# Attention and an FFN with ternary weights: ternary blocks moved between stages, the means' matmul one tile later, and the FFN's maxima in pieces of 128 tokens

**Profile.** One profiled execution on the slowest core, in us unless ns is written; L12 is line 12 of the kernel. 1 busy time (PEld: TensorE's weight loads), 2 busy tenths in 40 slices (PEclk: granted clock), 3 DMA queues, 4 the chain that ended last, 5 costly groups with the idle time before them and its releaser, 6 DMA issues.

```text
span 2045.3 us, 28196 instructions; the slowest of 8 cores (2038.8 to 2045.3 us)
## 1 busy us (share of the span) xinstructions
PE 1869.1 (91%) x8836; PEld 842.4 (41%) x8836; DVE 1344.4 (66%) x1966; ACT 1059.6 (52%) x1431; POOL 618.4 (30%) x628
## 2 busy tenths in 40 slices
PE   6999999989998989899965898998989989899898
PEld 2444444434444444444522343443434434344343
DVE  2237474655667575784596787777867778777692
ACT  4326363531605134061553857848577585766851
POOL 4001101001010010101351744717357273562720
PEclk9999999998999999999987999999999999999999
DMA  9974747454445454557010011011110111101012
GB/s 139 172 184 132 218 134 221 128 156 125 132 137 147 126 158 110 177 137 222 6 41 32 21 42 62 22 41 42 49 55 21 42 42 59 45 21 49 34 42 83
DMA packets 108100, 194.87 MB, mean 95 GB/s; under 512 B 20912, under 2 KB 49584, under 8 KB 106928
## 3 DMA queue, kind: packets, MB, share of 16 engines
q1 hardware_dynamic: 90416, 125.95, 20.6%
q0 software_dynamic: 17536, 67.12, 13.7%
HBM read 167.87 MB, written 50.33 MB: 107 GB/s over the span
## 4 chain that ended last, share of the span: by engine, by line
PE 48%; DVE 17%; issue 11%; ACT 9%; another core or an unknown queue 6%; POOL 5%; DMA 3%; DVEq 1%; POOLq 0%; ACTq 0%; SPq 0%
PE pA L486 16%; PE pB L874 16%; PE pA L802 10%; PE pB L653 4%; DVE Z L735 3%; ACT X L679 3%; DVE X L701 2%; POOL R L712 2%; POOL R L716 2%; ACT R L730 2%; DVE X L663 2%; ACT Z L691 2%; ACT R L686 2%; DMA w2T_sc<-X 1%
## 5 line engine op out<-in xcount | busy, mean ns | idle before, releaser
L653 PE MATMUL pB<-xT_sb,R 128*128 128x512 bf16 x2048 | 492.7, 390 | 73.7 <-DVE X L663 72.5
L874 PE MATMUL pB<-xT_sb,R 128*128 128x512 bf16 x2048 | 458.2, 385 | 44.7 <-ACT R L882 25.6
L802 PE MATMUL pA<-R 128*128 128x512 fp8e4 x2048 | 474.6, 381 | 4.7 <-ACT R L791 4.7
L486 PE MATMUL pA<-R 128*128 128x512 bf16 x1984 | 444.4, 381 | 1.3 <-DVE Z L401 0.8
L712 POOL TENSOR_TENSOR R<-X,R 128x512 f32<-128x512 f32 x240 | 312.5, 1303 | 334.6 <-DVE X L701 304.7
L653 PEld LDWEIGHTS pB<-xT_sb,R 128*128 128x128 fp8e4 x2048 | 199.9, 100 | 341.3 <-issue 127.6
L882 ACT ACTIVATE R<-pB 128x512 bf16<-128x512 f32 x256 | 152.6, 596 | 335.2 <-PE pB L874 334.8
L874 PEld LDWEIGHTS pB<-xT_sb,R 128*128 128x128 bf16 x2048 | 200.5, 99 | 292.4 <-issue 64.2
L802 PEld LDWEIGHTS pA<-R 128*128 128x128 bf16 x2048 | 201.4, 98 | 253.4 <-issue 19.1
L486 PEld LDWEIGHTS pA<-R 128*128 128x128 bf16 x1984 | 194.4, 99 | 234.7 <-issue 8.9
L679 ACT ACTIVATE X<-X,cwb_sb 128x512 f32<-128x512 f32 x256 | 206.5, 806 | 141.5 <-DVE X L663 133.5
(11 more groups left out here) (97 smaller groups left out, 1075.0 us busy)
## 6 DMA issues: line engine op xcount, KB each, us to landing
X<-w1T SPq DMA_DIRECT2D x128, 256.0 KB, 3.7
X<-w2T SPq DMA_DIRECT2D x128, 256.0 KB, 3.7
Z<-x POOLq DMA_DIRECT2D x32, 512.0 KB, 4.7
y_sc<-Z POOLq DMA_DIRECT2D x32, 512.0 KB, 4.1
Z<-y_sc SPq DMA_DIRECT2D x32, 512.0 KB, 3.3
out<-Z SPq DMA_DIRECT2D x32, 512.0 KB, 2.7
xT_sb<-xT POOLq DMA_DIRECT2D x8, 1024.0 KB, 11.6
R<-kT POOLq DMA_DIRECT2D x16, 512.0 KB, 38.0
```

Of the source, the lines that this page charges most:

```text
L486: O("tensor", lambda t: t.matmul(dst, g_sb[:, k * TA + 128 * tt:k * TA + 128 * (tt + 1)], V_sb[:, k * D + dw * h:k * D + dw * (h + 1)], st ...
L653: O("tensor", lambda t, c=c, j=j, lo=lo: t.matmul(pB[:, lo:lo + TA], W1T[:, j * H + 128 * c:j * H + 128 * (c + 1)], yqTw[:, j * TA:(j + 1) ...
L802: O("tensor", lambda t, k=k, h=h, tt=tt, pr=pr: t.matmul(pA[:, 1024 * pr + 512 * h:1024 * pr + 512 * (h + 1)], hq[:, TA * k + 128 * tt:TA ...
L874: O("tensor", lambda t, ss=ss, j=j, lo=lo: t.matmul(pB[:, lo:lo + TA], KT[:, kcol(ss, j):kcol(ss, j) + 128], xT_sb[:, j * TA:(j + 1) * TA] ...
```

**Timings so far.**

| what | value |
|---|---|
| time, median of 3 runs | 2047.94 us (2047.64 to 2049.47) |
| profiled execution, its own time | 2046.89 us |
| its span on the slowest core (core 7) | 2045.3 us |
| TensorE busy | 1869.1 us, 91% |
| VectorE busy | 1344.4 us, 66% |
| ScalarE busy | 1059.6 us, 52% |
| GpSimd busy | 618.4 us, 30% |
| maxima over eight chunks and half a window (line 735) | x64, 2286 ns each on average |
| middle tap on ScalarE (line 691) in the window from 1245 us | 0.70 to 0.72 us each |
| the same tap on VectorE (line 701) | x151, 1018 ns each on average |

**Computes.**

```python
# attention over learned key and value tokens, then an FFN, each with a residual and a layer norm
scores = einsum('bld,sd->bls', x, key_tokens)          # 4096 key tokens, D = 1024
g = gelu(scores)
w = g / norm(g, axis=-1) * sqrt(4096)
x = layernorm(x + einsum('bls,sv->blv', w, value_tokens))
def act_quant(x):                                       # 8 bits, by each token's largest magnitude
    s = 127 / max(abs(x), axis=-1); return clip(round(x * s), -128, 127) / s
def weight_quant(w):                                    # -1, 0 or 1, by the mean magnitude of the whole matrix
    s = 1 / mean(abs(w)); return clip(round(w * s), -1, 1) / s
h = einsum('bsd,hd->bsh', act_quant(x), weight_quant(w1))     # hidden 4096
h = silu(depthwise_conv1d(h, conv_w, conv_b))                 # 3 taps over the tokens
x = layernorm(x + einsum('bsd,hd->bsh', act_quant(h), weight_quant(w2)))
```

**Modification.** The totals of the means stay where they were, and their matmul follows three steps of `wstep` later. Behind a batch's last value tile 4 ternary blocks are issued in place of 8, and in the score loop three units in four take one in place of about five in eight. In the FFN the middle tap of chunks 1, 3 and 5 goes from ScalarE and GpSimd to VectorE; each chunk from the seventh on takes a step of the second matmul, and 7 steps in place of 14 stand behind the loop; the maxima of eight chunks are taken in four pieces of 128 tokens beside four successive chunks (from chunks 12, 20 and 28) in place of two of 256; the steps of the second layer norm start at chunk 0.

```diff
@@ -317,14 +317,17 @@
             wst["free"][b] = sums_ok[1] = sc.cur("ve")
         issue_wload()
 
-    def mean_finalize():
+    def sums_total():
         O("vector", lambda v: v.reduce_sum(wtot[:, 0:1], wsum[:, 0:nU1], axis=AX.X),
           W(*sums_ok), "ve")
         O("vector", lambda v: v.reduce_sum(wtot[:, 1:2], wsum[:, nU1:nU1 + nU2], axis=AX.X),
           W(*sums_ok), "ve")
+        wst["tot_ok"] = sc.cur("ve")
+
+    def mean_finalize():
         O("tensor", lambda t: t.matmul(pC[:, 8:10], ones_sq[:], wtot[:],
                                        start=True, stop=True),
-          W(sc.cur("ve"), consts_ok, last["pC"]), "pe")
+          W(wst["tot_ok"], consts_ok, last["pC"]), "pe")
         O("vector", lambda v: v.tensor_scalar(wtot[:], pC[:, 8:10], 1.0 / (H * D), 1e-5,
                                               ALU.mult, ALU.max), W(sc.cur("pe")), "ve")
         last["pC"] = sc.cur("ve")
@@ -353,12 +356,18 @@
 
     means = list(range(nU))
     terns = list(range(nU, 2 * nU))
+    pause = []
 
     def wstep(n, on_act=False):
         for _ in range(n):
             if means:
                 mean_unit(means.pop(0), on_act)
                 if not means:
+                    sums_total()
+                    pause[:] = [None] * 3
+            elif pause:
+                pause.pop()
+                if not pause:
                     mean_finalize()
             elif terns:
                 tern_unit(terns.pop(0))
@@ -669,7 +678,7 @@
             fr[f"S{w % 2}"] = sc.cur("ve")
 
     def tap_mid(c):
-        return win[0] > 0 and c % 2 == 1 and c < h32 - 2
+        return win[0] > 0 and c % 2 == 1 and 6 <= c < h32 - 2
 
     def all_vector(c):
         return c >= h32 - 2
@@ -897,7 +906,7 @@
             sq_free[b] = acc_ok
             if later:
                 later.pop(0)()
-            elif i > 0 and (means or ss % 2 or ss % 8 == 0 or i == nA - 1):
+            elif i > 0 and (means or ss % 4 != 2 or i == nA - 1):
                 wstep(1)
             if ss % 8 == 5 and pend_yq:
                 emit_yq(*pend_yq.pop(0))
@@ -954,7 +963,7 @@
             steps = ln1(n, tt, zb, pA[:, 512 * b0:512 * b0 + D],
                         ((pA_free, b0), (pA_free, b0 + 1)), mm_ok, rl2_ok)
             if tt == nT - 1 and i + 1 < nA:
-                wstep(8, True)
+                wstep(8 if means else 4, True)
                 later += steps
                 continue
             for q, step in enumerate(steps):
@@ -1037,7 +1046,7 @@
         for c in range(h32):
             if c < 4:
                 take(mm, 8)
-            elif c >= 6 and c % 4 != 3:
+            elif c >= 6:
                 take(mm, 1)
             m3(w1, c)
             if first and c < 16:
@@ -1051,19 +1060,19 @@
             if first:
                 handover(c)
             else:
-                if c in (12, 20, 28):
-                    part_max(c - 12, 8, 0, TA // 2, runmax if c == 12 else pm)
-                if c in (13, 21):
-                    part_max(c - 13, 8, TA // 2, TA, runmax if c == 13 else pm)
-                    if c > 13:
-                        join_max(w1)
+
+                o, q = divmod(c - 12, 8)
+                if c >= 12 and q < 4:
+                    part_max(8 * o, 8, 128 * q, 128 * q + 128, pm if o else runmax)
+                if c == 24:
+                    join_max(w1)
             if c % 2 == 1 and halves:
                 quant(w, 1, halves.pop(0))
             if c == 9 and not first and w1 + 1 < nW:
                 s_ready = s_prep_a(w1 + 1, diag)
             if c == 12 and not first and w1 + 1 < nW:
                 s_prep_b(w1 + 1, s_ready, diag)
-            if not first and 2 <= c < 28:
+            if not first and c < 28:
                 step_due()
 
         silu(w1, 28, 2)
@@ -1072,7 +1081,7 @@
         silu(w1, 30, 2)
         if w1 + 1 < nW:
             load_window(w1 + 1)
-        take(mm, 14)
+        take(mm, 7)
         step_due()
         if first:
 
@@ -1090,7 +1099,6 @@
             part_max(28, 4, 0, TA, pm0)
             join_max(0)
         else:
-            part_max(16, 8, TA // 2, TA, pm)
             join_max(w1)
             part_max(24, 4, 0, TA, pm)
             join_max(w1)
```

**Predicted.** Most of the kernel was taken as bound by TensorE, so its stops count: 2047.9 - 12.5 (means) - 24 (ternary blocks) - 25 (FFN) = 1986 us, between 1970 and 2014; faster by over 0.2%: 0.92.

**Effect.** Faster: a run takes 3.0% less time than it did.

The changed kernel takes 1988.74 us, the median of four runs, against 2048.70 us before. One run of each kernel (2161.28 and 2256.17 us) and some runs of the experiments were disturbed, with one die at a lower clock, and all times behind this sentence are of the other runs: here 1983.70, 1985.92 and 1991.57 us, against 2047.64, 2047.94 and 2049.47 us before. The ratio is 0.9701, with a 95% interval of 0.9668 to 0.9733: faster by 3.0%. The prediction was 1986 us, in a range of 1970 to 2014 us.

A forecast was written before the change was run, and what follows sets the result against it.

The forecast's parts named there:

- The means' matmul one value tile later: Attention half: TensorE meets finished totals, removing the 10.2 us wait and the slow stretch behind it; gain about 12.5 us.
- Four ternary blocks ahead of a batch's first sum in place of eight: Score blocks: the sum comes some 6 us earlier, covering TensorE's 5.19 us stop; 4 x 7 = 28 us in four batches.
- The price of the blocks left over when the last scores end: End of the last batch: about five left-over blocks delay weight loads; 4 us taken off, also for more score-loop blocks.
- The FFN's windows: FFN: shorter TensorE stops, less a longer wait at the transposes; 3.5 us a window, seven windows, about 25 us.
- Maxima half as long delay an evacuation less: FFN window: VectorE's maxima, 2.29 us each before, are halved and delay evacuations less; no separate size given.
- One maximum leaves the tail: FFN window: one maximum fewer behind the loop, counted as a gain; no separate size given.
- Three taps taken from ScalarE: FFN window: the change at three chunks frees ScalarE of about 2.1 us, counted as a gain.
- The cover of the seven matmul steps lost from the tail: FFN window's tail: seven matmul pairs leave, about 3 us of cover, so the wait at the transposes grows.
- The stop of 4.24 us near chunk 12: Steady FFN window: TensorE's stop with slow matmuls behind it, named first among what the FFN change would shorten.
- The way to the other side: Weights held up over 10 us, windows' tails outgrowing loop gains (6 us in seven), score stops only moved; slower: 0.04.

**Why the time came out as predicted, and which terms did not.**

The time was right, at 1986 us predicted and 1988.74 us measured, but that it came so close is luck: of the sum's four terms two were wrong, by some 14 and 10 us in opposite directions. The main cause of the gain: TensorE no longer stands still behind VectorE's long pieces of work. Two places carry it, about alike. In the attention half fewer ternary blocks stand ahead of the first sum of squares and the means' matmul meets totals that are done (-41.5 us). In the FFN's windows the maxima come in shorter pieces, with one fewer behind the loop (-35.3 us); with the maxima alone put back as before the kernel took 2023.24 us and a window 125.6 us, as long as before the change. Against the gain stand 18 us lost between the halves.

- **The means' matmul one value tile later, forecast to gain 12.5 us: right.** Its wait of 10.2 us is gone and the 32 matmuls behind it take 7.07 us in place of 9.47. That is 10.2 + 2.4 = 12.6 us.
- **Four ternary blocks ahead of a batch's first sum in place of eight, forecast to gain 4 x 7 = 28 us in four batches: right.** Together with the means the trace gives 41.5 us, against 12.5 + 28 = 40.5 us forecast. TensorE's waits in the score blocks fell from 25.6 to 5.0 us over the span; the rest are the matmuls behind each stop, of which the first eight took 3.54 us and now take 1.89.
- **The price of the blocks left over when the last scores end, taken as 4 us: wrong, it is 18 us on the slowest cores, 16 on the average of all eight.** The prediction saw that some five left-over blocks delay the weight loads. The step that failed is the price: what stands behind these loads was not followed. Six blocks are made after VectorE's last sum; the FFN's loads start 15.9 us behind the end of the scores in place of 0.3. TensorE then waits 3.96 us for the tokens' scales, whose preparation stands behind the blocks on VectorE, and 9.63 us for the tokens at the windows' borders, whose small loads stand last in the queue behind 9 MB of weights and tokens; slow matmuls follow. Before, these small loads had all landed 46 us after the first of the FFN's loads began, and TensorE came to them 47.8 us after it, so a delay of more than 2 us had to show. In the changed kernel, and with a block in every unit of the last batch but one, TensorE could go on 48.4 and 47.6 us after the first load. With the blocks spread over seven score units in eight the wait was gone, and from the last scores to the FFN's second matmul it took 178.9 us in place of 199.1, against 180.6 before. Most of that came back as a longer score loop: the whole kernel took 1979.57 us, some 6 us less than the changed one.
- **The FFN's windows, forecast to gain 3.5 us each: right in direction, 5.0 us measured, and for partly other reasons.** Three reasons and one cost had been named.
  - Maxima half as long delay an evacuation less: right, and the larger part. With pieces of 256 tokens, all inside the loop, and all else as changed, a window took 123.2 us in place of 120.4, and stops of 1.5 to 1.6 us came back where the pieces stand. VectorE had less work in it then, 97.8 us in place of 101.0.
  - One maximum leaves the tail (the work behind the loop): right. With it put back as well, a window took 125.6 us, as long as before the change (125.3), and the whole kernel 2023.24 us. Of these last 2.4 us some 1.6 are longer stops (10.2 us in a window in place of 8.6), 1.0 of them before the transposes (3.61 us in place of 2.58); the rest are slow matmuls behind them.
  - Three taps taken from ScalarE were counted as a gain: wrong beside the short maxima. With these taps alone back on ScalarE and GpSimd a window was 1.1 us shorter, at 119.3 us, and the kernel took 1975.84 and 1978.40 us. The step that failed was to count the 2.1 us freed on ScalarE (1.8 measured) and not the price of three taps on VectorE. VectorE, which does the evacuations, got 3.4 us more work in a window (100.99 in place of 97.60 us busy), and TensorE's stop near the seventh chunk grew from 0.20 to 1.53 us.
  - The cover of the seven matmul steps lost from the tail was counted as a cost of about 3 us: wrong, the moved steps cost 0.3 us. With the steps as before a window took 120.1 us; the wait before the transposes was gone, but the stops inside the loop of one window were 5.5 us in place of 3.7. TensorE waits about as long in either place (5.5 and 5.8 us in all).
  - The stop of 4.24 us near chunk 12, which the prediction named first, was not where the gain lay. It stayed away with the taps alone put back (the longest stop in the loop was then 0.86 us), and also with the maxima alone put back, where the window was none the shorter for it. In the kernel before, VectorE waited 1.28 and 1.15 us for ScalarE there and then took a maximum of 2.29 us ahead of the evacuation that ended the stop; changing either the maxima or the rest broke it up.
- **The way to the other side, near 2060 us,** supposed that the left-over blocks delay the weights by over 10 us, which they did, and that each window's tail grows by more than the loop gains, which it did not: the wait before the transposes grew by 0.6 us a window.

What was not run: the maxima alone on the kernel before, without the moved taps and steps and the earlier layer norm. That they would bring the whole 5 us by themselves is argued from putting the others back one by one, not shown; and the earlier start of the layer norm's steps was never put back alone. The means' matmul and the four blocks were not put back one at a time either: how their 41.5 us divide is read from the timelines.

**What to carry to other kernels.**

Where one engine evacuates for another that is nearly full, the length of its single pieces of work counts as much as their sum: cut what is not urgent into shorter pieces, spread them, and take it out of the stretch in which everybody waits for it. When work is moved away from one place, follow the last piece to where it now ends, and everything that is queued behind it, the smallest load included. And a busy engine ahead of a stop is not yet its cause: put the suspected work back alone and look at the stop. A stop that is gone is not yet time won either: add up all stops of the stretch.

**What the runs showed of the hardware that was not expected.**

**A tap on VectorE takes twice as long beside an addition of GpSimd.** The same tap on VectorE in the changed kernel, in one stretch:

```profile
1288.39 1.57 DVE L710 SCALAR_TENSOR_TENSOR X<-X,cwb_sb 128x512 f32<-128x512 f32 x1
...
1293.11 1.74 DVE L710 SCALAR_TENSOR_TENSOR X<-X,cwb_sb 128x512 f32<-128x512 f32 x1
...
1295.63 0.74 DVE L710 SCALAR_TENSOR_TENSOR X<-X,cwb_sb 128x512 f32<-128x512 f32 x1
```

And GpSimd beside it:

```profile
1288.11 1.30 POOL L725 TENSOR_TENSOR R<-Z,R 128x512 f32<-128x512 f32 x1
...
1293.02 1.29 POOL L725 TENSOR_TENSOR R<-Z,R 128x512 f32<-128x512 f32 x1
1294.45 0.47 POOL L736 TENSOR_TENSOR R<-X,R 128x4 f32<-128x4 f32 x1
```

In these rows the tap takes 0.74 us when no addition of GpSimd runs and 1.57 and 1.74 us when one of 1.30 us runs at the same time; over the whole trace the 70 taps without such an addition took 0.74 to 0.75 us and the others up to 1.85. VectorE's maxima of 128x2048, with one input, took 2.29 us in the kernel before, the 39 beside an addition of GpSimd like the 9 without one. So a tap moved to VectorE cost more than the shortest of its rows says. The Trainium skill, "GPSIMD Engine Reference", section 1 (Specifications), says that GpSimd's way to SBUF is shared with VectorE and that instructions of VectorE with two SBUF inputs contend there; the tap is one, and these rows agree.

**Small loads land late behind large ones.** The seven loads of the border tokens (4 KB each) were issued behind 9 MB in the same queue: the issue of one of them took 22.9 us, and from issue to landing they needed 3.9 us in the median and 28.1 us at most. The other six were issued only after that long issue had ended. The Trainium skill, "DMA: Bandwidth & Descriptors", section "Queues, rings and completion order", says that an engine takes a queue's descriptors in the order of its ring; the rows agree as far as they go: the first small load landed at 905.08 + 28.1 = 933.2 us, beside the 4 MB ahead of it in the queue at 896.13 + 37.7 = 933.8 us.

**A score unit with a ternary block takes VectorE 1.80 us** (in the last batch the additions between which a block stands start at 866.51, 868.31 and 870.11 us), a little more than TensorE's 1.73 us for its eight matmuls. With a block in three units of four TensorE stopped in the score blocks for 5.0 us over the whole span; with seven of eight it stopped for 4.71 and 3.53 us in two batches.

**How TensorE ran after a stop.** With the maximum back in the tail the granted clock was 0.97 over a window (the higher level, 2.4 GHz, for most of it), against 0.99 and 1.00 in two windows of the changed kernel; the four transposes took 1.09 us behind a stop of 3.61 us and 0.63 us behind one of 2.06 us. The length of the stop alone does not decide it: another window with the maximum in the tail had the same stop of 3.61 us, and there the transposes took 0.63 us and the granted clock was 1.00. The stretch from the last scores to the FFN's second matmul was granted 0.87 before, 0.85 with the blocks left over and 0.88 with them placed earlier.
